# Softmax probabilities scaled in place by GpSimd, in place of reciprocals that are widened, transposed and multiplied in behind the values

## The chip, the cores and the metric

The kernel runs on 1 core of one Trainium2 chip. The metric is the device time of one execution in microseconds (us), shown as the median over the runs.

## The reference: what is computed

One layer with adaptive layer norm, over 16 batches of 256 tokens with 128 features. The first half (the "a" items below) is a single-head causal attention; the second half is a block with rotary grouped attention (16 query heads, 4 key/value heads, 64 dimensions each) and a mixture of 8 experts.

```python
h = _layernorm(x) * (1 + ca) + sa
x = x + ga * _L0_attn_ref(h, W, b)
h = _layernorm(x) * (1 + cb) + sb
x = x + gb * _L0_ffn_ref(h, ...)
# inside _L0_ffn_ref:
scores = jnp.einsum('btghk,bThk->bghtT', qg, k)
scores = jnp.where(mask, scores, -jnp.inf) / np.float32(np.sqrt(K))
p = jax.nn.softmax(scores, axis=-1)
out = jnp.einsum('bghtT,bThv->btghv', p, v).reshape(b, t, HQ * V)
return out @ wo
```

The change concerns the division of `softmax`: each row of exponentials is divided by its sum, either before the product with the values or behind it.

## The kernel before, in words

All data is float32. The batches go through a software pipeline that is written out by hand: for each engine a string (`PE_ORDER`, `DVE_ORDER`, `ACT_ORDER`, `POOL_ORDER`, `SP_ORDER`, lines 86 to 108) lists the items of one turn of the loop, here called a period. Each `<` moves an item one batch back and each `>` one batch on, and `work` (L114) turns a string into the engine's instruction stream. One period does the work of one batch, spread over about six batches that are in flight. Each engine works strictly in its own order and waits on semaphores. After the 16 batches comes the expert stage: 39 blocks of 128 rows go through the experts and are scattered to the output.

The rotary attention of one batch is cut into three units (`UNITS`, L77). Units 0 and 1 are the second half of the tokens (rows 128 to 255) with two groups of heads each, so 256 keys per row; unit 2 is the first half with all four groups and 128 keys per row. For a unit `u` and each key/value head `kv` the items are:

- `q_S` (PE, L588 to L605): mask and scores into the four banks `scores`. It waits for the exponentials of the unit before, since there is one set of banks.
- `q_m` (DVE, L1117): the negated row maximum. `q_e` (ACT, L815): the exponentials into `probs`, with their row sums in `psum_of`, one ACTIVATE for each group.
- `q_r` (DVE, L1127): the reciprocals `rden` of the sums.
- `q_T` (PE, L616 to L626): four 128x128 transposes of `probs` into a ring bank. `q_c` (ACT, L825): its copy to `probsT`.
- `q_x` (POOL, L958 to L967): `rden`, repeated 64 times along the free axis, into `widened`. `q_R` (PE, L627 to L634): four transposes of it. `q_b` (ACT, L832): the copy to `spread`. There are four such triples per batch, one each for units 0 and 1 and two for unit 2.
- `q_V` (PE, L635 to L650): the product with the values, transposed. `q_o` (DVE, L1140 and L1144): the product times `spread`, into `attnT`.
- `t_wo` (PE, L699): the output projection over `attnT`.

All these PE results except the scores go through a ring of four PSUM banks (`ring`), which `ring_uses` hands out in the order of `PE_ORDER`. GpSimd (POOL) also does the adds of the rotary embedding (`f_k`, `f_q0` to `f_q3`, L956), the reciprocal roots (L937, L939), the base rows (`t_base`, L974 to L984) and the scatter of rows (`s_send`, L992). In `DVE_ORDER` stand the two-input instructions of the layer norm (L1187, L1191) and of the rotary products (L1203, L1204).

## Time and profile before

| what | value |
| --- | --- |
| median of 3 runs | 708.91 us (708.11 to 711.63) |
| the profiled execution, its own time | 710.07 us |
| its span | 708.3 us |
| mean granted TensorE clock | 0.954 of full speed |
| busy PE / PEld / DVE / ACT / POOL | 636.7 / 515.1 / 532.9 / 473.3 / 328.1 us |

The span runs from the first to the last instruction of the program; the rest of the execution's own time lies around it. PE is TensorE's matmuls, PEld its weight loads (which run beside them), DVE is VectorE, ACT ScalarE, POOL GpSimd. The end of a matmul is modelled, so two neighbouring groups overlap in their durations; what a group costs in the stream is read from the start of one to the start of the next. The strings of digits give the busy share of 40 slices of 17.7 us, in tenths.

### The profile page before, as it was taken

The numbers are of one execution on the slowest core, as the hardware profiler recorded it, in microseconds if no ns is written. First come the engines' busy times: TensorE is split into PE (matmuls) and PEld (weight loads), VectorE is DVE, ScalarE is ACT, GpSimd is POOL, SyncE is SP. The second block draws the span as 40 slices with busy tenths as digits, with TensorE's granted clock in tenths as the row PEclk, the third lists the DMA queues.
The fourth block names the chain that finished last, engine by engine and source line by source line (L and its number), as shares of the span: only waits on it lengthen the run. The fifth ranks groups of instructions, "written<-read, shape, count | busy, mean of one in ns | idle before, by whom it ended". The sixth has DMA issues, their size and how long they took to land.

```text
span 708.3 us, 18774 instructions
## 1 busy us (share of the span) xinstructions
PE 636.7 (90%) x6009; PEld 515.1 (73%) x6009; DVE 532.9 (75%) x1661; ACT 473.3 (67%) x1760; POOL 328.1 (46%) x492
## 2 busy tenths in 40 slices
PE   4648899999999999999999999999999988619993
PEld 2536678787878787878787878787777866409993
DVE  4437776888888888888888888888887664466883
ACT  1325887777778786969687878787787766105552
POOL 1124352536463646464646455545364534322675
PEclk9769999999999999999999999999999999858997
DMA  6887300010101010101010101000010100027730
GB/s 178 275 325 283 116 2 20 1 29 10 50 16 43 24 35 25 35 25 35 25 34 25 35 29 30 31 8 31 7 34 1 34 18 25 29 61 194 214 96 8
DMA packets 36544, 44.18 MB, mean 62 GB/s; under 512 B 4390, under 2 KB 30194, under 8 KB 36448
## 3 DMA queue, kind: packets, MB, share of 16 engines
q1 hardware_dynamic: 33152, 35.74, 16.4%
q0 software_dynamic: 3296, 7.25, 2.8%
q8 instruction: 50, 0.82, 0.5%
q14 instruction: 46, 0.38, 0.2%
HBM read 20.88 MB, written 23.76 MB: 63 GB/s over the span
## 4 chain that ended last, share of the span: by engine, by line
PE 79%; DVE 5%; DMA 4%; issue 3%; POOL 3%; SPq 3%; ACT 3%; POOLq 0%; DVEq 0%; ACTq 0%
PE scores L602 13%; PE ring L625 12%; PE ring L648 11%; PE ring L573 10%; PE ring L699 8%; PE scores L755 4%; PE scores L596 4%; PE ring L633 4%; PE ring L763 2%; DMA x_in<-in_L_attn_x 2%; ACT probs L815 2%; PE ring L689 1%; PE ring L658 1%; POOL qT L956 1%; PE ring L670 1%
## 5 line engine op out<-in xcount | busy, mean ns | idle before, releaser
L815 ACT ACTIVATE probs<-scores,negmax 128x128 f32<-128x128 f32 (+1 forms) x512 | 209.1, 452 | 1.2 <-DVE negmax L1117 1.2
L1117 DVE TENSOR_REDUCE negmax<-scores 128x2 f32<-128x512 f32 (+1 forms) x192 | 121.7, 683 | 36.9 <-PE scores L602 35.7
L825 ACT COPY probsT<-ring 128x512 f32<-128x512 f32 x192 | 103.2, 591 | 61.2 <-PE ring L625 61.1
L956 POOL TENSOR_TENSOR qT<-turned 128x256 f32<-128x256 f32 x128 | 91.9, 739 | 79.1 <-DVE turned L1204 79.1
L815 ACT ACTIVATION_READ_ACCUMULATOR probs<-scores,negmax 128x1 f32 x512 | 121.7, 238 | 0.0
L625 PE MATMUL ring<-ident,probs 128*128 128x128 f32 x768 | 102.8, 276 | 4.7 <-ACT probs L815 3.5
L625 PEld LDWEIGHTS ring<-ident,probs 128*128 128x128 f32 x768 | 86.6, 142 | 22.3 <-issue 16.4
L602 PE MATMUL scores<-kT,qT 32*128 32x128 f32 (+1 forms) x2048 | 100.2, 338 | 0.0
L648 PE MATMUL ring<-probsT,vtok 128*64 128x256 f32 (+1 forms) x640 | 93.3, 429 | 0.0
L602 PEld LDWEIGHTS scores<-kT,qT 32*128 32x128 f32 x2048 | 81.1, 188 | 16.0 <-issue 13.5
L573 PE MATMUL ring<-xrT,wqkv_sb 128*128 128x256 f32 x320 | 85.9, 395 | 1.4 <-ACT probsA L851 1.4
L965 POOL COPY widened<-rden 128x512 f32<-128x512 f32 x64 | 39.2, 613 | 93.6 <-PE ring L633 52.1
L648 PEld LDWEIGHTS ring<-probsT,vtok 128*64 128x64 f32 x640 | 41.7, 136 | 35.8 <-issue 17.9
L1203 DVE TENSOR_TENSOR turned<-ring,rope 128x512 f32<-128x512 f32 x80 | 54.9, 686 | 13.9 <-PE ring L573 13.7
L573 PEld LDWEIGHTS ring<-xrT,wqkv_sb 128*128 128x128 f32 x320 | 56.5, 196 | 9.0 <-issue 2.3
L699 PE MATMUL ring<-wo_sb,attnT 128*128 128x128 f32 x512 | 61.4, 279 | 0.0
L699 PEld LDWEIGHTS ring<-wo_sb,attnT 128*128 128x128 f32 x512 | 60.1, 196 | 0.5 <-issue 0.4
L1204 DVE TENSOR_TENSOR turned<-ring,rope 128x512 f32<-128x512 f32 x80 | 54.3, 678 | 0.0
L1003 POOL DMA_INDIRECT out_dram<-qT,result_row x39 | 39.2, 1005 | 32.6 <-DVE result_row L1316 18.1
L755 PE MATMUL scores<-qT,probs 128*128 128x128 f32 x312 | 43.8, 286 | 0.0
L832 ACT COPY spread<-ring 128x512 f32<-128x512 f32 x64 | 38.0, 597 | 7.8 <-PE ring L633 7.8
L755 PEld LDWEIGHTS scores<-qT,probs 128*128 128x128 f32 x312 | 40.5, 203 | 0.0
(198 smaller groups left out, 1130.3 us busy)
## 6 DMA issues: line engine op xcount, KB each, us to landing
expert_rows<-zeros SPq DMA_DIRECT2D x4, 3104.0 KB, 16.3
h<-expert_rows SPq DMA_DIRECT2D x20, 194.0 KB, 2.7
base_all<-expert_rows SPq DMA_DIRECT2D x19, 194.0 KB, 2.9
mod_in<-modulation_rows SPq DMA_DIRECT2D x16, 192.0 KB, 3.3
w_sb<-in_L_ffn_w SPq DMA_DIRECT2D x24, 128.0 KB, 2.9
x_in<-in_L_attn_x SPq DMA_DIRECT2D x16, 128.0 KB, 2.2
xf<-modulation_rows SPq DMA_DIRECT2D x16, 128.0 KB, 4.8
out_dram<-xf SPq DMA_DIRECT2D x16, 128.0 KB, 1.9
```

The costliest lines, as they stand in the source:

```text
L573: last = mm(bank[:, m * T:(m + 1) * T], wqkv_sb[:, columns + m * P:columns + (m + 1) * P], xrT[:, :], start=True, stop=True)
L602: last = mm(scores[kv][:, m * nk:(m + 1) * nk], qT[k][rows, g, a, i * P:(i + 1) * P], kT[k][rows, a, 0:nk], start=False, stop=a == 1, skip ...
L625: last = tr(bank[:, at:at + P], probs[p][:, kv, first:first + P], ident[:, :])
L648: last = mm(bank[K * m:K * m + K, at:at + width], vtok[k][:, kt, kv, :], probsT[p][:, kv, kt * width:(kt + 1) * width], start=kt == 0, sto ...
L699: last = mm(bank[:, i * D:(i + 1) * D], attnT[k][:, ch, i * P:(i + 1) * P], wo_sb[:, ch, :], start=ch == 0, stop=ch == NCH - 1)
L755: last = mm(scores[j % DEEP][:, m * P:(m + 1) * P], we[j % WBUFS][:, m * P:(m + 1) * P], xbT[j % 2], start=True, stop=True)
L815: last = nc.scalar.activation(probs[p][:, kv, m * nk:(m + 1) * nk], scores[kv][:, m * nk:(m + 1) * nk], ACT.Exp, bias=negmax[p][:, kv, m:m ...
L825: emptied(nc.scalar.copy(probsT[unit(u, n)[1]][:, kv, :], bank_of(f"q_T{u}{kv}", n)[:, :]), f"q_T{u}{kv}", n)
L956: last = nc.gpsimd.tensor_tensor(dst[:, a, :], by_cos[:, a, :], by_sin[:, 1 - a, :], ALU.add)
L1117: v.tensor_reduce(negmax[p][:, kv, 0:len(groups)], scores[kv][:, :].rearrange("p (g t) -> p g t", g=len(groups)), AX_X, ALU.max, negate=Tr ...
L1203: tt(by_cos[:, :, :], both, rope[:, 0:1, :].to_broadcast([P, 2, T]), ALU.mult)
L1204: emptied(tt(by_sin[:, :, :], both, rope[:, 1:3, :], ALU.mult), item, n)
```

## The change

GpSimd multiplies the exponentials in place by their row's reciprocal (`q_n`: for each head `kv` one TENSOR_SCALAR for each group, 128x256 in units 0 and 1, 128x128 in unit 2, so 32 instructions per batch). The transposes `q_T` now wait for this scaling where they waited for the exponentials. `q_x`, `q_R` and `q_b` are gone with their tiles, and `q_o` copies the values where it multiplied them. The reciprocal waits for the scaling of the unit before the last in the place of the widening. The five order strings are written anew; of each a line or less stands here.

```diff
 UNITS = [(1, (0, 1)), (1, (2, 3)), (0, (0, 1, 2, 3))]
-
-SPREADS = ["0", "1", "20", "21"]
...
 PE_ORDER = """
-    q_T23<<< q_T21<<< q_T02<< q_R20<<< f_k<< q_R21<<< f_q0<< q_V21<<< q_V20<<< t_cum<<< f_q1<< q_T01<< q_T10<<
...
+    q_S0< q_T20<< q_T10<< t_xfT<< q_T23<< q_T12<< f_k< t_logits<< f_q0< q_T22<< a_sa f_q1< q_T21<< q_S1< q_V21<<
...
 POOL_ORDER = """
-    a_rms<< t_rms<< f_q3<< q_x21<< f_q2<< q_x20<< a_rstd> q_x0< a_rstd2< f_k< f_q0< s_send<< t_base<< q_x1<
-    f_q1<
+    q_n11<< q_n12<< q_n13<< a_rstd2< q_n10<< q_n20<< t_rms<< q_n23<< q_n22<< a_rstd> f_q3<< q_n21<< f_k<
+    s_send<< q_n01< q_n03< f_q0< a_rms< f_q1< q_n00< q_n02< f_q2< t_base<<
 """
 
 SP_ORDER = """
-    d_store<<<< d_gate<<< d_load>>>
+    d_load>>> d_store<<<< d_gate<<<
...
-WIDENED = places_in(POOL_ORDER, "q_x")
+NORMED = places_in(POOL_ORDER, "q_n")
...
-        rden = [sb(f"rden{k}", [P, 16]) for k in range(2)]
-        widened = [sb(f"widened{k}", [P, 512]) for k in range(2)]
+        rden = [sb(f"rden{k}", [P, HKV, 4]) for k in range(2)]
...
-        spread = [sb(f"spread{k}", [P, 512]) for k in range(2)]
...
-                    pe.wait_ge(s_exps, EXPS[f"q_e{u}{kv}", n])
+                    pe.wait_ge(s_normed, NORMED[f"q_n{u}{kv}", n])
...
-                elif item[0:3] == "q_R":
-                    u = int(item[3])
-                    i, groups = UNITS[u]
-                    number, p = unit(u, n)
-                    pe.wait_ge(s_wide, WIDENED["q_x" + item[3:], n])
-                    for m in range(4):
-                        last = tr(bank[:, m * P:(m + 1) * P], widened[SPREADS.index(item[3:]) % 2][:, m * P:(m + 1) * P],
-                                  ident[:, :])
...
-                elif item[0:3] == "q_b":
-                    part = "q_R" + item[3:]
-                    m = SPREADS.index(item[3:])
-                    taken(act, "q_V" + SPREADS[m - 2], n if m >= 2 else n - 1)
-                    made(act, part, n)
-                    emptied(nc.scalar.copy(spread[m % 2][:, :], bank_of(part, n)[:, :]), part, n)
...
-                elif item[0:3] == "q_x":
-
-                    u = int(item[3])
-                    m = SPREADS.index(item[3:])
-                    made(pool, "q_R" + SPREADS[m - 2], n if m >= 2 else n - 1)
+                elif item[0:3] == "q_n":
+                    u, kv = int(item[3]), int(item[4])
+                    i, groups = UNITS[u]
+                    p = unit(u, n)[1]
+                    nk = (i + 1) * P
                     pool.wait_ge(s_rden, RECIPROCALS[f"q_r{u}", n])
-                    first = 8 * int(item[4:] or 0)
-                    nc.gpsimd.tensor_copy(widened[m % 2][:, :].rearrange("p (c d) -> p c d", d=K),
-                                          rden[unit(u, n)[1]][:, first:first + 8].unsqueeze(2).to_broadcast([P, 8, K])
-                                          ).then_inc(s_wide, 1)
+                    for m in range(len(groups)):
+                        part = probs[p][:, kv, m * nk:(m + 1) * nk]
+                        last = nc.gpsimd.tensor_scalar(part, part, rden[p][:, kv, m:m + 1], None, ALU.mult)
+                    last.then_inc(s_normed, 1)
...
-                    wait(dve, s_wide, max(WIDENED[f"q_x{older}{half}", m] for half in halves(older)) if m >= 0 else 0)
+                    wait(dve, s_normed, max(NORMED[f"q_n{older}{kv}", m] for kv in range(HKV)) if m >= 0 else 0)
                     dve.wait_ge(s_exps, all_exps(u, n))
                     groups = len(UNITS[u][1])
-                    v.reciprocal(rden[p][:, 0:HKV * groups].rearrange("p (h g v) -> p h v g", h=2, v=2),
-                                 psum_of[p][:, :, 0:groups].rearrange("p (h v) g -> p h v g", h=2)).then_inc(s_rden, 1)
+                    v.reciprocal(rden[p][:, :, 0:groups], psum_of[p][:, :, 0:groups]).then_inc(s_rden, 1)
...
-                    over = spread[SPREADS.index(item[3:]) % 2][:, :]
                     made(dve, "t_wo0", n - 2)
-                    taken(dve, f"q_R{u}{half}", n)
                     made(dve, part, n)
...
-                        emptied(tt(to[:, :, groups[0]:groups[-1] + 1, :],
-                                   bank_of(part, n)[:, :].rearrange("p (v g t) -> p v g t", **shape),
-                                   over.rearrange("p (v g t) -> p v g t", **shape), ALU.mult), part, n)
+                        emptied(v.tensor_copy(to[:, :, groups[0]:groups[-1] + 1, :],
+                                              bank_of(part, n)[:, :].rearrange("p (v g t) -> p v g t", **shape)), part, n)
...
```

What moves is shown at two places. The first is GpSimd, where unit 2 of one batch follows unit 1 (`q_x21` and its like before, `q_n10` and `q_n20` now). Before:

```order
L965 COPY widened0<-rden1 128x512 [waits rden_ready,ring_full0]
L937 TENSOR_SCALAR var_eps<-mv 128x2 [waits var_ready]
L939 TENSOR_TENSOR rstd<-var_eps,small 128x2 [waits var_eps_ready]
L965 COPY widened0<-rden0 128x512 [waits rden_ready,ring_full3]
L937 TENSOR_SCALAR var2_eps<-mv2 128x2 [waits var2_ready]
L939 TENSOR_TENSOR rstd2<-var2_eps,small 128x2 [waits var2_eps_ready]
L956 TENSOR_TENSOR kT1<-turned10,turned11 128x256 [waits ring_free0,scores_full]
```

And now, where L948 is the scaling, L919 and L921 are the reciprocal roots and `ms3` belongs to `t_rms`:

```order
L919 TENSOR_SCALAR var2_eps<-mv2 128x2 [waits var2_ready]
L921 TENSOR_TENSOR rstd2<-var2_eps,small 128x2 [waits var2_eps_ready]
L948 TENSOR_SCALAR probs1<-probs1,rden1 128x256 [waits rden_ready]
L948 TENSOR_SCALAR probs1<-probs1,rden1 128x256
L948 TENSOR_SCALAR probs0<-probs0,rden0 128x128 [waits rden_ready]
L948 TENSOR_SCALAR probs0<-probs0,rden0 128x128 x3
L919 TENSOR_SCALAR ms3_eps<-ms3 128x2 [waits ms3_ready]
L921 TENSOR_TENSOR rms3<-ms3_eps,small 128x2 [waits ms3_eps_ready]
```

One copy of 512 elements for a half or a whole unit has become two instructions of 256 or four of 128 for each head, and `t_rms` stands between the first and the second head of unit 2.

The second place is PE, right behind the scores of unit 0. Before, a transpose of unit 1, one of `widened` and that of `xf`:

```order
L602 MATMUL scores3<-kT1,qT1 128x256
L625 MATMUL ring3<-ident,probs1 128x128 [waits exponentials_ready,ring_free3]
L625 MATMUL ring3<-ident,probs1 128x128 x3
L633 MATMUL ring0<-ident,widened1 128x128 [waits rden_widened,ring_free0]
L633 MATMUL ring0<-ident,widened1 128x128 x3
L706 MATMUL ring1<-ident,xf1 128x128 [waits xf_ready,ring_free1]
```

Now (L598 are the scores, L621 the transposes of `probs`, L694 that of `xf`):

```order
L598 MATMUL scores3<-kT1,qT1 128x256
L621 MATMUL ring3<-ident,probs0 128x128 [waits probs_scaled,ring_free3]
L621 MATMUL ring3<-ident,probs0 128x128 x3
L621 MATMUL ring0<-ident,probs1 128x128 [waits probs_scaled,ring_free0]
L621 MATMUL ring0<-ident,probs1 128x128 x3
L694 MATMUL ring1<-ident,xf1 128x128 [waits xf_ready,ring_free1]
```

The transposes of `widened` are gone, and the first head of unit 2 is transposed right behind the next batch's first scores, behind a wait on GpSimd.

## Rows read from the trace of the kernel before

**Rows 1.** page: busy time; 40 slices of PE; its clock

```profile
PE 636.7 (90%) x6009; PEld 515.1 (73%) x6009; DVE 532.9 (75%) x1661; ACT 473.3 (67%) x1760; POOL 328.1 (46%) x492
...
PE   4648899999999999999999999999999988619993
...
PEclk9769999999999999999999999999999999858997
```

**Rows 2.** windows, one period: us; busy PE, PEld, DVE, ACT, POOL; clock, DMA

```profile
303.43:337.93 34.50, 34.50 (x346) 27.68 (x344) 29.43 (x93) 27.10 (x102) 18.02 (x29) 1.00 0.10 31
sum 138.00, PE 138.00 PEld 110.62 DVE 117.10 ACT 108.27 POOL 71.92; mean PE 34.50 PEld 27.66 DVE 29.28 ACT 27.07 POOL 17.98
```

**Rows 3.** timeline of DVE: start, duration; MAX8 of batches 0, 1, 15

```profile
130.93 0.24 DVE L1229 MAX8 top<-logits 128x8 f32<-128x8 f32 x2
...
165.43 0.24 DVE L1229 MAX8 top<-logits 128x8 f32<-128x8 f32 x2
...
619.25 0.24 DVE L1229 MAX8 top<-logits 128x8 f32<-128x8 f32 x2
```

**Rows 4.** the page's chain of waits that ended last, by line

```profile
PE scores L602 13%; PE ring L625 12%; PE ring L648 11%; PE ring L573 10%; PE ring L699 8%; PE scores L755 4%; PE scores L596 4%; PE ring L633 4%; PE ring L763 2%; DMA x_in<-in_L_attn_x 2%; ACT probs L815 2%; PE ring L689 1%; PE ring L658 1%
```

**Rows 5.** timeline of PE in one period: start, duration

```profile
307.00 0.60 PE L633 MATMUL ring<-ident,widened 128*128 128x128 f32 x4
307.43 1.03 PE L573 MATMUL ring<-xrT,wqkv_sb 128*128 128x256 f32 x4
308.30 0.60 PE L633 MATMUL ring<-ident,widened 128*128 128x128 f32 x4
```

**Rows 6.** POOL groups, four periods: xcount, busy us, mean ns, idle before

```profile
L956 POOL TENSOR_TENSOR qT<-turned 128x256 f32<-128x256 f32 x32 | 23.0, 740 | 20.7 <-DVE turned L1204 20.7
L965 POOL COPY widened<-rden 128x512 f32<-128x512 f32 x16 | 9.8, 611 | 19.4 <-PE ring L633 12.4 <-DVE rden L1127 7.0
L992 POOL DMA_INDIRECT expert_rows<-xf,scatter_idx x8 | 8.4, 1056 | 1.9 <-issue 1.9
...
L939 POOL TENSOR_TENSOR rms<-ms_eps,small 128x2 f32<-128x2 f32 x8 | 5.7, 708 | 0.7
...
L974 POOL TENSOR_TENSOR base_tmp<-xf,drop_score 128x256 f32<-128x256 f32 x4 | 2.4, 610 | 6.9 <-DVE drop_score L1274 6.9
...
L937 POOL TENSOR_SCALAR var_eps<-mv 128x2 f32<-128x2 f32 x8 | 1.5, 193 | 0.7
```

**Rows 7.** single DVE lines, four periods: duration ns min/median/max

```profile
L1187 DVE SCALAR_TENSOR_TENSOR xn<-base_all,mv,mod_in x8: 299/525/752, 218.0 to 321.9; 128x128 f32<-128x128 f32 x8
...
L1191 DVE SCALAR_TENSOR_TENSOR h<-xn,rstd,mod_in x8: 699/758/817, 219.0 to 323.3; 128x128 f32<-128x128 f32 x8
```

**Rows 8.** timeline of DVE and POOL: start us, duration us, instruction

```profile
321.68 0.97 DVE L1187 SCALAR_TENSOR_TENSOR xn<-base_all,mv,mod_in 128x128 f32<-128x128 f32 x2
...
321.89 0.61 POOL L965 COPY widened<-rden 128x512 f32<-128x512 f32 x1 [1.75 <-DVE rden L1127]
...
322.47 1.50 POOL L956 TENSOR_TENSOR qT<-turned 128x256 f32<-128x256 f32 x2
...
322.68 1.44 DVE L1191 SCALAR_TENSOR_TENSOR h<-xn,rstd,mod_in 128x128 f32<-128x128 f32 x2
```

**Rows 9.** groups by line, engine DVE, four periods

```profile
L1117 DVE TENSOR_REDUCE negmax<-scores 128x4 f32<-128x512 f32 x16 | 10.3, 683 | 0.4
...
L1144 DVE TENSOR_TENSOR attnT<-ring,spread 128x512 f32<-128x512 f32 x8 | 5.5, 685 | 0.1
```

**Rows 10.** groups by line, engine ACT, four periods

```profile
L825 ACT COPY probsT<-ring 128x512 f32<-128x512 f32 x48 | 25.8, 591 | 11.0 <-PE ring L625 11.0
...
L832 ACT COPY spread<-ring 128x512 f32<-128x512 f32 x16 | 9.5, 596 | 2.2 <-PE ring L633 2.2
```

**Rows 11.** windows of 32 us at the end of the main stage

```profile
566.00:598.00 32.00, 28.43 (x280) 21.49 (x272) 18.11 (x60) 22.63 (x88) 10.84 (x16) 0.95 0.06 19
598.00:630.00 32.00, 13.91 (x105) 10.66 (x105) 18.71 (x94) 4.71 (x14) 13.49 (x19) 0.77 0.09 30
```

More of the change, by code:

```diff
@@ L90 @@
+    q_V1<< q_V20<< a_ta t_cum<< f_q2< q_T03< a_pva f_v< q_T01< f_q3< q_T02< q_T00< a_xnT> q_S2< q_V0< t_rank<<
+    a_va> t_wo1< t_wo0< q_T11< a_qk> f_xrT q_T13<
 """
 DVE_ORDER = """
-    f_q3<< q_m02< a_st> q_o1<< a_va a_sa t_logits<< t_top<< q_r0< q_m11< q_m10< q_m12< q_m13< f_k< f_q0< q_o21<<
-    q_o20<< t_cum<< a_xn> f_q1< t_keep<< t_score<< q_m21< t_rank<< q_m22< q_m23< q_m20< q_o0< q_r1< a_ln2< a_pva
-    f_q2< q_r2< t_wo< t_row<< a_x2 t_xf< q_m00 q_m03 q_m01
+    q_r2<<< a_ln2<< t_xf<<< q_m02<< q_m01<< q_m03<< q_m00<< f_k<< t_logits<<< f_q0<< t_top<<< q_r0<< a_sa<
@@ L359, in adaln_layer @@
         s_rden = sem("rden_ready")
-        s_wide = sem("rden_widened")
+        s_normed = sem("probs_scaled")
         s_var = sem("var_ready")
@@ L1139, in _ @@
                         shape = dict(v=2, g=len(groups))
-                        emptied(tt(to[:, :, groups[0]:groups[-1] + 1, :],
-                                   bank_of(part, n)[:, :].rearrange("p (v g t) -> p v g t", **shape),
-                                   over.rearrange("p (v g t) -> p v g t", **shape), ALU.mult), part, n)
-                    else:
-                        emptied(tt(to[:, int(half), :, :], bank_of(part, n)[:, :].rearrange("p (g t) -> p g t", t=P),
-                                   over.rearrange("p (g t) -> p g t", t=P), ALU.mult), part, n)
+                        emptied(v.tensor_copy(to[:, :, groups[0]:groups[-1] + 1, :],
+                                              bank_of(part, n)[:, :].rearrange("p (v g t) -> p v g t", **shape)), part, n)
+                    else:
+                        emptied(v.tensor_copy(to[:, int(half), :, :],
+                                              bank_of(part, n)[:, :].rearrange("p (g t) -> p g t", t=P)), part, n)
                 elif item == "a_st":
```

10 lines of the change are left out of this document (5 added, 5 removed).

## The prediction

> **What bounds the kernel now.** I read the page first, for the shares and the slices. PE is busy for 636.7 of 708.3 us, and from slice 6 to slice 32 it stands at 9 with a granted clock of 9, that is at its upper level of 2.4 GHz [rows 1]. The reader should see one long stage in which nothing but PE is full. The windows of single periods make this sharp: a period takes 34.50 us, PE is busy in all of it, DVE in 29.3, ACT in 27.1 and POOL in 18.0 [rows 2]. The timeline of DVE gives the cadence: MAX8 comes at 130.93 for batch 0 and at 165.43 for batch 1, again 34.50 us apart, and at 619.25 for batch 15 [rows 3]. The chain of waits says the same by line: the largest lines are all of PE, and the transposes of `widened` (L633) alone have 4% of the span on it, 28 us [rows 4]. So what PE does in the main stage is paid in full, and the other engines have slack: 5.2 us a period on DVE, 7.4 on ACT, 16.5 on POOL. The stage ends less full: in its last two windows of 32 us PE is busy for 28.4 and for 13.9 us [rows 11]. There the chain of one batch's steps decides.
>
> **What the change takes off PE.** A group of four transposes of `widened` costs what lies between its start and the next group's start: 307.00 to 307.43, so 0.43 us (its modelled duration of 0.60 overlaps the next) [rows 5]. Four groups per batch and 16 batches make 64 x 0.43 = 27.5 us, which fits the 28 us of the chain. At full load the period should fall by 4 x 0.43 = 1.7 us, to 32.8. The ring of banks is asked for four results fewer per period, which could spare waits, and the new order could cost some. I put both at nothing, since PE has no idle time to be won in rows 2, and allow 0.5 us a period either way, some 6.5 us over the 13 periods that the 27 full slices of 17.7 us hold.
>
> **What it takes off ACT.** Four copies of 596 ns per batch, 2.4 us a period [rows 10]. ACT has slack, so this is worth nothing by itself.
>
> **What it does on DVE.** The four multiplications of 685 ns behind the values become copies of the same 512 elements out of PSUM. No such copy is in the trace. The nearest row from below is the maximum, which reads one input of the same size and takes 683; from above it is the multiplication itself [rows 9]. I take 683: nothing gained, and under PE in any case. The reciprocal keeps its size and only writes in another order.
>
> **What it puts on GpSimd.** It loses four widening copies of 611 ns, 2.4 us a period, and keeps 18.0 - 2.4 = 15.5 us. It gains 16 multiplications of 128x256 and 16 of 128x128 by a scalar per row. The trace has none of that size. From below: a TENSOR_SCALAR of two elements costs 193 ns and the copy of 512 elements 611 [rows 6], so 0.82 ns an element with one streamed input, which gives 0.40 and 0.30 us. From above: an add of two tensors of 256 elements costs 740 ns [rows 6], which gives 0.74 and, for 128, 0.46 us. Between them stands L974, a multiplication of 256 elements by a value per row that is read as a second tensor: 610 ns, so 0.61 and 0.40. The scaling streams one tensor and takes its scalar once, as the copy streams one tensor, so I take the low end: 16 x 0.40 + 16 x 0.30 = 11.2 us. GpSimd is then busy for 15.5 + 11.2 = 26.7 of 32.8 us. It is no longer a quiet engine, yet it is not the bound: PE covers it, by 6 us. If that cover goes, each us beyond it is a us per period.
>
> The trace says of a one-input copy 611 ns for 512 elements. The GPSIMD Engine Reference of the Trainium skill (Performance versus the Vector engine) gives some 1.8 cycles an element as the best for an unrolled loop, 769 ns for 512 elements; for a copy the trace is below that. With its 1.8 cycles and 193 ns in front, an estimate, a scaling would cost 0.58 and 0.39 us, GpSimd would be busy for 31 us, and the sum below would come out 1.4 us later.
>
> **What it does to waits.** The first head's transpose of a unit could start as soon as that head's exponentials were there. Now it waits for all four heads, the reciprocal and the scaling. In the order of PE, T20 stands behind the next batch's first scores, 2.5 us after the last exponential of unit 2 that those scores wait for; the reciprocal and four scalings are 0.2 + 1.2 = 1.4 us. It fits. T23 comes 1.1 us later, and GpSimd puts `t_rms` (about 0.9 us) and 1.2 us of scaling in between: it fits barely. Behind these two stand all of PE's work and, through the ring, ACT's copies. For units 0 and 1 the distance in the order is 5 us or more. On GpSimd a scaling that waits for `q_r` has the rotary adds queued behind it, and DVE's next rotary product waits for those, having two buffers; the slack of 6 us a period pays for it. SP's queue now issues the load of x ahead of the store and the gate of the same turn; it loads three batches ahead, so nothing.
>
> **The end of the stage.** In the last two windows PE is not full. Four groups of batch 15 and two of batch 14 lie there and save nothing: 6 x 0.43 = 2.6 us given back. And the last unit's chain grows: sixteen scalings of 0.30 us in place of none, 4.8 us, with the transposes behind them. The expert stage is untouched.
>
> **Sum.** -27.5 + 2.6 + 4.8 = -20 us against the profiled execution's 710.07, so 690. That execution lies 1.2 us above the median, which I leave inside the range.
>
> **Rivals.**
>
> 1. **GpSimd comes close to the bound.** At the price of L974 a batch's scalings take 16 x 0.61 + 16 x 0.40 = 16.2 us, and GpSimd 31.7, with 1 us of gaps of its own that rows 6 show (the issue of its scatters alone 1.9 us in four periods). That is the period of 32.8, so no wait in its order is absorbed any more. With 0.8 us more per period and 1.6 on the last chain: 690 + 10.4 + 1.6 = 702. For it: the nearest multiplication has this price. Against it: that one streams two tensors.
>
> 2. **GpSimd becomes the bound; slower.** At the price of its two-tensor adds a batch's scalings take 16 x 0.74 + 16 x 0.46 = 19.2 us; GpSimd needs 34.8 + 1.0 = 35.8 us a period, 3.0 more than PE. 13 x 3.0 = 39, and 16 x 0.16 = 2.6 on the last chain: 732. It decides from about 18 us of scalings per batch, 0.69 and 0.43 us each, from where GpSimd's period passes 34.5. For it: nearly all of GpSimd's large instructions have this price, and none by a scalar is seen. Against it: the copy. The same page of the Trainium skill calls GpSimd the wrong choice for ordinary elementwise arithmetic; followed to the letter it speaks for this rival.
>
> 3. **DVE and GpSimd hold each other up.** L1187 takes 299 ns or 752 and L1191 never under 699, though both are of one size [rows 7]. The long ones start while a GpSimd instruction runs: the L1187 of 752 ns starts with the widening copy at 321.89 and the L1191 behind it beside the rotary adds at 322.47 [rows 8]. So a DVE instruction with two SBUF inputs is held until GpSimd's current one ends. With GpSimd busy for 81% of the period and not 52%, some 19 more such instructions per period could each wait half a scaling, 0.2 us: 3.8 us on DVE's 29.3, above the period of 32.8. With 1.2 us more a period the time is 706: no change. Against it: the scalings are half as long as the adds, so the waits already there shrink. The trace agrees here with the SBUF — State Buffer page of the Trainium skill (Who interferes with whom), which has the pair of ports that both engines share taken whole for an instruction.
>
> 4. **The waits eat the gain.** If PE stands before T20, T23 and their like for as long as the dropped groups took, 1.7 us a period, the time is 710 to 714. The order would have to be placed badly in every period; at 0.40 and 0.30 us it is not.
>
> **Chances and range.** The forecast has 0.60, rival 1 0.12, rival 2 0.12, rival 3 0.11 and rival 4 0.05. A measurement of this kernel can tell about 0.5% (3.5 us) from no change, so faster means under 705.4. The forecast, rival 1 and a third of rival 3 lie there: 0.76. The rest of rival 3 and half of rival 4 are no change, 0.11; the remainder is slower, 0.13. The range starts at 676: the full 27.5 us with no loss at the end is 683, less 6.5 for waits that vanish. It ends at 712, to take in rivals 1 and 3; rival 2 and little else is left out.
>
> **What would show it.** Right: MAX8 at full load 32.5 to 33.3 us apart, PE busy throughout, scalings of 0.35 to 0.45 and 0.25 to 0.35 us, GpSimd at 26 to 28 us a period, and a last batch that takes some 5 us longer from its exponentials to the projection. Wrong: scalings above 0.6 us; idle time of PE in full periods that ends with GpSimd; DVE busy for over 31 us a period with L1187, L1191 and the small two-input instructions stretched; copies behind the values that differ much from 683 ns.

## The result, and the profile after

The changed kernel takes 853.22 us (median of 4 runs, 850.97 to 854.39) beside 710.27 us of the kernel before (4 runs, 708.11 to 711.98): the ratio is 1.201, with a 95% interval of 1.196 to 1.206. It is slower by a fifth. The forecast of 690 and its range of 676 to 712 are both wrong. The profiled execution took 850.97 us, with a span of 849.1.

The head of its page, part 1, three of the strings of part 2 (a digit is the busy share of a slice of 21.2 us, in tenths), and the first line of part 4, the chain by engine:

```profile
PE 662.6 (78%) x5753; PEld 521.4 (61%) x5753; DVE 546.3 (64%) x1661; ACT 446.4 (53%) x1696; POOL 669.2 (79%) x940
...
PE   4777698988787878787888887888787878653994
...
POOL 1156979897979889898979798989898988932675
PEclk9999998988999999999999999999989997786998
...
POOL 61%; PE 21%; issue 8%; DVE 5%; ACT 1%; DMA 1%; SPq 1%; POOLq 0%; DVEq 0%; ACTq 0%
```

The nines of PE [rows 1] are sevens and eights now, POOL has taken their place, and the chain, which was PE's before [rows 4], is GpSimd's for 61% of the span. The costliest groups of the page (busy us, mean ns of one, idle time ahead and what ended it), then the same line with its two shapes apart, between 300 and 600 us:

```profile
L948 POOL TENSOR_SCALAR probs<-probs,rden 128x128 f32<-128x128 f32 (+1 forms) x512 | 383.1, 767 | 55.1 <-DVE rden L1109 54.8
...
L621 PE MATMUL ring<-ident,probs 128*128 128x128 f32 x768 | 129.6, 310 | 116.1 <-POOL probs L948 114.6
```

```profile
L948 POOL TENSOR_SCALAR probs<-probs,rden 128x256 f32<-128x256 f32 x112 | 102.0, 927 | 26.1 <-DVE rden L1109 25.9
L948 POOL TENSOR_SCALAR probs<-probs,rden 128x128 f32<-128x128 f32 x112 | 65.9, 607 | 0.0
```

This is most of the answer in two rows. A scaling takes 927 and 607 ns, not 400 and 300. A batch needs 16 x 0.927 + 16 x 0.607 = 24.5 us of them. The windows of two whole periods, from MAX8 to MAX8 on DVE (363.76, 408.12 and 452.48 us, so 44.36 us each, where the period before was 34.50 [rows 2, 3]), with all engines and then with L948 alone:

```profile
363.77:408.13 44.36, 36.43 (x328) 28.18 (x328) 30.50 (x93) 25.32 (x100) 39.27 (x57) 0.92 0.09 23
408.13:452.49 44.36, 36.45 (x328) 28.21 (x328) 30.48 (x93) 25.32 (x100) 39.26 (x57) 0.92 0.09 24
```

```profile
408.13:452.49 44.36, 23.98 (x33) 0.92 0.09 24
```

The columns are PE, PEld, DVE, ACT and POOL, then the granted clock. GpSimd is busy for 39.26 of 44.36 us, 23.98 of them scaling, so 15.3 with all its other work (15.5 in the prediction). DVE has 14 us to spare and ACT 19. The rest of GpSimd's period is one long wait and small gaps. Its timeline in the second of these windows:

```profile
413.03 3.63 POOL L948 TENSOR_SCALAR probs<-probs,rden 128x256 f32<-128x256 f32 x4
416.64 1.40 POOL L938 TENSOR_TENSOR qT<-turned 128x256 f32<-128x256 f32 x2
...
420.50 3.62 POOL L948 TENSOR_SCALAR probs<-probs,rden 128x256 f32<-128x256 f32 x4
424.10 1.42 POOL L938 TENSOR_TENSOR qT<-turned 128x256 f32<-128x256 f32 x2
...
427.76 0.72 POOL L966 TENSOR_TENSOR xf<-base_all,base_tmp 128x256 f32<-128x256 f32 x1
432.19 5.49 POOL L948 TENSOR_SCALAR probs<-probs,rden 128x256 f32<-128x256 f32 x6 [3.69 <-DVE rden L1109]
```

GpSimd stands for 3.69 us, until 432.19, for the reciprocal of the next unit. What holds that reciprocal up is an earlier scaling. The timeline of all engines shows the way round:

```profile
419.54 0.51 ACT L803 ACTIVATE probs<-scores,negmax 128x256 f32<-128x256 f32 x1
...
424.26 1.06 PE L621 MATMUL ring<-ident,probs 128*128 128x128 f32 x8 [3.32 <-POOL probs L948]
...
427.65 2.36 PE L598 MATMUL scores<-kT,qT 32*128 32x128 f32 x56
...
430.09 1.89 DVE L1099 TENSOR_REDUCE negmax<-scores 128x4 f32<-128x512 f32 x3 [4.54 <-PE scores L598]
...
431.89 0.19 DVE L1109 RECIPROCAL rden<-psum_of 128x8 f32<-128x8 f32 x1
```

PE stands 3.32 us for unit 0's last scalings, which end at 424.1. Only then come their transposes (`q_T02`, `q_T00`), and behind them in PE's order the scores of unit 2 (`q_S2`), on DVE three maxima of unit 2, and at 431.89 the reciprocal for which GpSimd waits. This reciprocal has 128x8 elements and the scalings behind it 128x256: it is unit 1's, `q_r1`. It needs nothing of the three maxima. Unit 1's last exponential is the first line above, over 11 us earlier; the reciprocal only stands behind the three in `DVE_ORDER`. Each period goes through this loop once: GpSimd, PE, DVE, GpSimd. So the period is not 39.3 us but 44.4. What an earlier reciprocal would give in this kernel was not tried.

Where the 140.8 us between the two spans (849.1 and 708.3) lie, by MAX8: the first comes at 144.8, not 130.9 (+13.9); the ten periods behind it take 440.8 us for 345.2 (+95.6); from the eleventh to the sixteenth 174.7 for 143.2 (+31.5); the expert stage behind it 88.8 for 89.0.

### The profile page after: what moved, and what is told of

The parts are those of the page before. It is cut to its first block, busy times and chain, and to the rows that moved or that the text cites. A ratio compares the mean times of both kernels' runs of the same rounds, so it can differ in the third digit from the quotient of the medians.

```text
span 849.1 us, 18450 instructions
## 1 busy us (share of the span) xinstructions
PE 662.6 (78%) x5753; PEld 521.4 (61%) x5753; DVE 546.3 (64%) x1661; ACT 446.4 (53%) x1696; POOL 669.2 (79%) x940
## 4 chain that ended last, share of the span: by engine, by line
POOL 61%; PE 21%; issue 8%; DVE 5%; ACT 1%; DMA 1%; SPq 1%; POOLq 0%; DVEq 0%; ACTq 0%
POOL probs L948 43%; POOL qT L938 7%; PE scores L598 5%; PE scores L743 3%; PE scores L592 3%; DVE negmax L1099 3%; PE ring L621 3%; POOL rms L921 3%; POOL kT L938 2%; POOL rstd L921 2%; POOL expert_rows L974 2%; PE ring L751 2%; PE ring L636 1%; PE ring L646 1%; POOL ms_eps L919 1%
## 5 line engine op out<-in xcount | busy, mean ns | idle before, releaser
L948 POOL TENSOR_SCALAR probs<-probs,rden 128x128 f32<-128x128 f32 (+1 forms) x512 | 383.1, 767 | 55.1 <-DVE rden L1109 54.8
L621 PE MATMUL ring<-ident,probs 128*128 128x128 f32 x768 | 129.6, 310 | 116.1 <-POOL probs L948 114.6
L813 ACT COPY probsT<-ring 128x512 f32<-128x512 f32 x192 | 113.0, 597 | 160.4 <-PE ring L621 160.2
L621 PEld LDWEIGHTS ring<-ident,probs 128*128 128x128 f32 x768 | 100.7, 160 | 147.8 <-issue 139.4
L598 PE MATMUL scores<-kT,qT 32*128 32x128 f32 (+1 forms) x2048 | 106.4, 355 | 0.0
L598 PEld LDWEIGHTS scores<-kT,qT 32*128 32x128 f32 x2048 | 88.1, 209 | 20.7 <-issue 18.3
L569 PE MATMUL ring<-xrT,wqkv_sb 128*128 128x256 f32 x320 | 95.5, 428 | 1.9 <-ACT qkA L825 1.3
L569 PEld LDWEIGHTS ring<-xrT,wqkv_sb 128*128 128x128 f32 x320 | 64.6, 219 | 10.2 <-ACT qkA L825 1.7
L1195 DVE SCALAR_TENSOR_TENSOR xf<-h,rms,g_bc 128x128 f32<-128x128 f32 x32 | 11.4, 395 | 61.3 <-POOL rms L921 61.3
L592 PE MATMUL scores<-mask_bf,ident_bf 128*128 128x256 bf16 (+1 forms) x192 | 44.6, 363 | 1.4 <-ACT probs L803 1.4
```

The costliest lines, as they stand in the source:

```text
L569: last = mm(bank[:, m * T:(m + 1) * T], wqkv_sb[:, columns + m * P:columns + (m + 1) * P], xrT[:, :], start=True, stop=True)
L592: mm(masked, ident_bf[:, :], mask_bf[:, :].unsqueeze(1).to_broadcast([P, 512 // nk, P]), start=True, stop=False, skip_group_check=True)
L598: last = mm(scores[kv][:, m * nk:(m + 1) * nk], qT[k][rows, g, a, i * P:(i + 1) * P], kT[k][rows, a, 0:nk], start=False, stop=a == 1, skip ...
L621: last = tr(bank[:, at:at + P], probs[p][:, kv, first:first + P], ident[:, :])
L813: emptied(nc.scalar.copy(probsT[unit(u, n)[1]][:, kv, :], bank_of(f"q_T{u}{kv}", n)[:, :]), f"q_T{u}{kv}", n)
L948: last = nc.gpsimd.tensor_scalar(part, part, rden[p][:, kv, m:m + 1], None, ALU.mult)
```

## The experiments

Their times stand beside runs of the kernel before on the same chip, whose medians were 708.9 to 711.1 us; the ratios are to these. A period is the distance of two MAX8 at full load.

### The operation by itself

`p1_alone` is the changed kernel with three turns of GpSimd instructions appended behind its last work, each waiting for the one before it, while nothing else runs (887.13 us).

```diff
+            by_row, gp = rden[0][:, 0, 0:1], nc.gpsimd
+            for turn in range(3):
+                for size in (128, 256, 512):
+                    z = zeros[:, 0:size]
+                    alone(gp.tensor_scalar(z, z, by_row, None, ALU.mult))
...
+                    alone(gp.tensor_scalar(z, z, 0.5, None, ALU.mult))
+                alone(gp.tensor_scalar(zeros[:, 256:512], zeros[:, 0:256], by_row, None, ALU.mult))
...
+                    alone(gp.tensor_tensor(z, z, by_row.to_broadcast([P, size]), ALU.mult))
+                alone(gp.tensor_tensor(zeros[:, 0:256], zeros[:, 0:256], zeros[:, 256:512], ALU.mult))
+                alone(gp.tensor_copy(zeros[:, 0:256], zeros[:, 256:512]))
```

> The changed kernel, with three turns of 12 GpSimd instructions appended behind its last scatter, each waiting for the one before it, while the other engines are idle; results unchanged. Price theory: the multiplication by a scalar per row has the price of the main stage here too, about 0.60 us for 128 elements and 0.92 for 256, with no VectorE beside it, and 1.55 for 512. Port theory (VectorE holds GpSimd up): alone it costs 0.30, 0.40 and 0.61. Where the cost sits: if it is the scalar read per row, the same with a constant costs 0.30 and 0.40; if it is the writing in place, the one that writes elsewhere is cheaper; if it is the operation, all forms of it cost the same. The same product written as two tensors, the second a broadcast: 0.40, 0.61 and 1.03 us.

Four of its lines, each with the shortest, the median and the longest duration in ns. In the first, second and fourth these are 128, 256 and 512 elements; the third is 256 elements written to another place:

```profile
L1002 POOL TENSOR_SCALAR zeros<-zeros,rden x9: 602/922/1562, 845.9 to 869.8; 128x128 f32<-128x128 f32 x3, 128x256 f32<-128x256 f32 x3, 128x512 f32<-128x512 f32 x3
...
L1005 POOL TENSOR_SCALAR zeros<-zeros x9: 527/847/1488, 849.3 to 873.0; 128x128 f32<-128x128 f32 x3, 128x256 f32<-128x256 f32 x3, 128x512 f32<-128x512 f32 x3
...
L1006 POOL TENSOR_SCALAR zeros<-zeros,rden x3: 922/922/922, 852.4 to 874.6; 128x256 f32<-128x256 f32 x3
...
L1009 POOL TENSOR_TENSOR zeros<-zeros,rden x9: 398/612/1039, 853.4 to 876.7; 128x128 f32<-128x128 f32 x3, 128x256 f32<-128x256 f32 x3, 128x512 f32<-128x512 f32 x3
```

With VectorE silent a TENSOR_SCALAR takes as long as in the kernel: no port is in it. Writing elsewhere changes nothing, and a constant in place of the row's scalar saves 75 ns at each size. The slope is (1562 - 602) / 384 = 2.5 ns an element. The same multiplication with the reciprocal read as a broadcast second tensor has (1039 - 398) / 384 = 1.67, and at 256 elements it takes 612 ns for 922. Two full tensors took 722 and a copy 396. So the form that streams less is the slower one, slower even than two full tensors.

The prediction cited the GPSIMD Engine Reference of the Trainium skill (Performance versus the Vector engine) for 1.8 cycles an element at best and took from it an estimate of 0.58 and 0.39 us; the same page of the Trainium skill (Engine selection) has one-input operations run at roughly line rate. For TENSOR_SCALAR the runs disagree with both, the estimate and the line rate: 922 and 602 ns. The copy is near the line rate: from 396 ns for 256 elements to 611 for 512 [rows 6] it takes 0.84 ns an element, 1.0 cycle at the 1.2 GHz that this page of the Trainium skill gives, an estimate. The 2.6 cycles for two inputs of this page of the Trainium skill, 555 ns for 256 elements at its 1.2 GHz, an estimate, with the 0.19 us in front that a two-element instruction shows, make 0.75: that agrees with 722.

### The rest of the change without its cost

`e3_two_elements` keeps every instruction, order and wait of the change and scales only the first two elements of each group; it leaves the division of the others out.

```diff
-                        part = probs[p][:, kv, m * nk:(m + 1) * nk]
+                        part = probs[p][:, kv, m * nk:m * nk + 2]
```

> Leaves out the scaling of all but the first two elements of each group, with all instructions, waits and orders of the changed kernel kept. Price theory: 32 instructions of 0.19 to 0.3 us make GpSimd 21 to 25 us a period, PE is the bound again, MAX8 32.5 to 33.3 us apart, 685 to 695 us. Theory of waits and order (the transposes that wait for all heads, the new order of GpSimd): the time stays above 710 us, with PE waiting for GpSimd though it is idle.

It takes 675.39 us, ratio 0.949 (0.944 to 0.955), with a period of 32.3. Windows of 300 to 500 us, of the kernel before, of the changed kernel and of this one, in that order:

```profile
300.00:500.00 200.00, 200.00 (x1998) 160.48 (x1998) 169.69 (x527) 156.32 (x595) 105.90 (x164) 1.00 0.09 28
```

```profile
300.00:500.00 200.00, 163.85 (x1459) 128.26 (x1461) 136.69 (x414) 115.70 (x450) 178.99 (x259) 0.92 0.09 23
```

```profile
300.00:500.00 200.00, 199.36 (x2062) 161.12 (x2063) 169.32 (x547) 152.57 (x615) 148.41 (x344) 1.00 0.11 27
```

This is 10 us less than the low end of what was expected. PE is full again. The whole 178 us between 853 and 675 hang on how many elements L948 scales, and the new orders and waits cost nothing that shows. Against the kernel before, its span is shorter by 7.0 us up to the first MAX8, by 21.7 in the ten full periods and by 6.4 from there to the last MAX8, and longer by 0.6 behind it.

`e5_before_without_path` is the kernel before, in its own orders, without `q_x`, `q_R` and `q_b`; `q_o` copies, and the division is left out.

```diff
-    q_T23<<< q_T21<<< q_T02<< q_R20<<< f_k<< q_R21<<< f_q0<< q_V21<<< q_V20<<< t_cum<<< f_q1<< q_T01<< q_T10<<
+    q_T23<<< q_T21<<< q_T02<< f_k<< f_q0<< q_V21<<< q_V20<<< t_cum<<< f_q1<< q_T01<< q_T10<<
...
-                        emptied(tt(to[:, :, groups[0]:groups[-1] + 1, :],
...
+                        emptied(v.tensor_copy(to[:, :, groups[0]:groups[-1] + 1, :],
```

> The kernel before, in its own orders, without the widening, the transposes of it, their copies and the multiplication behind the values (the values are copied), so the division is left out. If the gain of the two-element kernel (710.7 to 675.4) is that of the work taken off PE, most of it is here too: 27.5 us off PE, less 2.6 at the end, so 683 to 688 us and a period of 32.8. If the new orders made most of the gain, this one stays at 695 us or more.

679.78 us, ratio 0.956 (0.951 to 0.961), period 32.7. That is 3 us under the expectation's low end. The removal alone is worth 31 us, and the new orders some 4 more (675.4, period 32.3).

### The same scaling in another form

`e1_two_tensors` computes the same product with the reciprocal as a broadcast second tensor, one instruction for each group; `e2_one_per_head` does it with one instruction of 512 elements for each head, 12 in a batch in place of 32. Their edits, first of the one, then of the other:

```diff
-                        last = nc.gpsimd.tensor_scalar(part, part, rden[p][:, kv, m:m + 1], None, ALU.mult)
+                        last = nc.gpsimd.tensor_tensor(part, part, rden[p][:, kv, m:m + 1].to_broadcast([P, nk]), ALU.mult)
```

```diff
-                    for m in range(len(groups)):
-                        part = probs[p][:, kv, m * nk:(m + 1) * nk]
-                        last = nc.gpsimd.tensor_scalar(part, part, rden[p][:, kv, m:m + 1], None, ALU.mult)
-                    last.then_inc(s_normed, 1)
+                    part = probs[p][:, kv, :].rearrange("p (g t) -> p g t", t=nk)
+                    over = rden[p][:, kv, 0:len(groups)].unsqueeze(2).to_broadcast([P, len(groups), nk])
+                    nc.gpsimd.tensor_tensor(part, part, over, ALU.mult).then_inc(s_normed, 1)
```

> The same 32 products per batch as two-tensor instructions whose second input is the reciprocal as a broadcast, same orders and waits. Price theory: 0.61 and 0.40 us each, 16.2 us a batch in place of 24.5; GpSimd's period of 44.4 falls by about 8 us to 36, and the time to 735 to 755 us. Theory of waits and order: the fall is under half of that. If a product costs the 0.73 of the other two-tensor instructions, 19 us a batch: period 39, 780 us.

> One two-tensor instruction of 512 elements for each head with a broadcast reciprocal, 12 per batch in place of 32, same orders and waits. Price theory: 1.03 us each at the slope of the 610 ns row, 12.4 us a batch, GpSimd 28 us busy a period with 4.7 us of waits behind it, so about at PE's 32.8: 690 to 705 us. At the slope of the two full tensors, 1.3 us each: 15.6 us a batch, period 35 to 36, 730 us. Theory of waits and order: above 740 us in either case.

The first takes 700.19 us, ratio 0.984 (0.979 to 0.989), period 34.0. That is far below the 735 to 755 expected: 8.0 us less scaling took 10.4 us off the period, since the wait for the reciprocal, 18.5 us between 300 and 500 us in the changed kernel, fell to 1.2 us. The second takes 694.11 us, ratio 0.976 (0.971 to 0.981), period 33.3; it has the lowest median of the versions that compute all of the layer. The groups of L948 in the first:

```profile
L948 POOL TENSOR_TENSOR probs<-probs,rden 128x256 f32<-128x256 f32 x96 | 56.3, 618 | 1.3 <-DVE rden L1109 1.2
L948 POOL TENSOR_TENSOR probs<-probs,rden 128x128 f32<-128x128 f32 x96 | 36.7, 414 | 0.0
```

That is the price of rival 1 to 1% and 4%: 16 x 0.618 + 16 x 0.414 = 16.5 us a batch, and its time of 702 is 1.8 us off, though by two errors against each other: its base of 690 was too high and its surcharge too low (below). In the second, the groups of GpSimd and, below them, of DVE that tell (300 to 500 us), and the same DVE group in `e3_two_elements`:

```profile
L948 POOL TENSOR_TENSOR probs<-probs,rden 128x512 f32<-128x512 f32 x72 | 74.3, 1050 | 4.4 <-DVE rden L1108 4.4
...
L1194 DVE SCALAR_TENSOR_TENSOR xf<-h,rms,g_bc 128x128 f32<-128x128 f32 x12 | 13.0, 1120 | 1.9 <-POOL rms L921 1.9
```

```profile
L1195 DVE SCALAR_TENSOR_TENSOR xf<-h,rms,g_bc 128x128 f32<-128x128 f32 x12 | 3.8, 351 | 9.1 <-POOL rms L921 9.1
```

The scalings are 12 x 1.05 = 12.6 us a batch, little more than the 11.2 of the forecast, yet the time is 19 us above `e3_two_elements`. A new thing shows: the product into `xf` takes 1120 ns for 351. It is a DVE instruction with two inputs in SBUF that starts beside a scaling and ends with it. The next two lines show two such products beside two scalings in this kernel, the last two the same place in the changed kernel:

```profile
319.95 2.08 POOL L948 TENSOR_TENSOR probs<-probs,rden 128x512 f32<-128x512 f32 x2
320.02 2.16 DVE L1194 SCALAR_TENSOR_TENSOR xf<-h,rms,g_bc 128x128 f32<-128x128 f32 x2 [0.32 <-POOL rms L921]
```

```profile
443.95 1.24 POOL L948 TENSOR_SCALAR probs<-probs,rden 128x128 f32<-128x128 f32 x2
444.00 0.72 DVE L1195 SCALAR_TENSOR_TENSOR xf<-h,rms,g_bc 128x128 f32<-128x128 f32 x2 [3.48 <-POOL rms L921]
```

Beside the two-tensor form the pair of products takes 2.16 us, beside TENSOR_SCALAR only 0.72. In `e1_two_tensors`, beside two-tensor scalings of 414 ns, one product takes 479 ns; in the changed kernel, beside the longer TENSOR_SCALAR of 607, it takes 400. So the hold goes by the form of the GpSimd instruction and not by its length alone. DVE is busy for 183.46 of 200 us here, 30.5 in a period of 33.3, and for 169.32 in `e3_two_elements`, 27.3 in 32.3: 3.2 us a period more. And PE stands for it: in these 200 us it is idle for 5.3, of which 3.8 go to the transposes of `xf` (us in total, times, longest):

```profile
PE ring L694 <- DVE xf L1194: 3.8, 6, 1.5
```

Is it this hold, or GpSimd's length?

### The port by itself

`e8_no_port` leaves the scaling out and lets GpSimd do in its place, for each head, a power of three elements, which takes almost as long and reads almost nothing.

```diff
+                    base = small[:, C_TOKEN:C_TOKEN + 3]
+                    slot = 3 * (NORMED[item, n] % 32)
+                    nc.gpsimd.tensor_tensor(roots[:, slot:slot + 3], base, small[:, C_HALF:C_HALF + 1].to_broadcast([P, 3]),
+                                            ALU.pow).then_inc(s_normed, 1)
```

> Orders and waits of the changed kernel, with the scaling left out and in its place, for each head, one GpSimd power of three elements that touches SBUF for a moment only and takes 0.7 to 1.1 us. GpSimd is then about as long busy as with one product of 512 elements for each head (694 us, period 33.3), but holds the port pair for almost none of it. Port theory: VectorE's two-input instructions L1165, L1195 and L1052 fall back to 300 to 350 ns, its busy time a period falls from 30.5 to about 27.3 us, and the time to about that of the two-element kernel, 674 to 680 us. Theory of GpSimd's own length: it stays at 690 us or more.

672.97 us, ratio 0.946 (0.942 to 0.951), period 32.3. The same two groups:

```profile
L949 POOL TENSOR_TENSOR roots<-small 128x3 f32<-128x3 f32 x77 | 65.4, 863 | 10.8 <-DVE rden L1110 10.7
...
L1196 DVE SCALAR_TENSOR_TENSOR xf<-h,rms,g_bc 128x128 f32<-128x128 f32 x12 | 3.7, 348 | 5.6 <-POOL rms L922 5.6
```

GpSimd works for 12 x 0.863 = 10.4 us a batch, in single pieces almost as long as the scalings, and the time does not rise: 348 ns for the product, 673 us in all. PE has no wait for `xf` any more. The 2.2 us that GpSimd is shorter per batch than in the version with one instruction per head would lie inside its slack in a full period (it is busy there for 164.10 of 200 us). So in full periods the difference comes from DVE instructions held by GpSimd's two-tensor ones. Of the 24.3 us between the two spans, 3.6 lie ahead of the first MAX8, 9.7 in the ten full periods and 11.2 from there to the last MAX8. In this last stretch the engines are not full, the argument from slack does not hold, and what part of the 11.2 the shorter GpSimd instructions bring is open.

The SBUF — State Buffer page of the Trainium skill (Who interferes with whom) has the pair of ports that both engines share locked for a whole instruction. The 1120 ns beside a scaling of 1050 agree. The 348 ns beside a power of 863 do not, nor does the pair of 0.72 us beside TENSOR_SCALAR: there the measurement decides, and the hold is shorter than the GpSimd instruction or absent.

### How far GpSimd may go

`e7_half_scaled` scales half of each group with TENSOR_SCALAR and leaves the other half out.

```diff
-                        part = probs[p][:, kv, m * nk:(m + 1) * nk]
+                        part = probs[p][:, kv, m * nk:m * nk + nk // 2]
```

> The changed kernel with its own operation, but only the first half of each group scaled (leaves out the scaling of the other half): 32 instructions of 128 and 64 elements, 0.60 and 0.45 us, 16.8 us a batch, about what the two-tensor form costs for all elements (16.5). If GpSimd's time alone decides, the time is that of the two-tensor kernel, 698 to 706 us, period 34. If the one-scalar operation does some other harm, it is clearly slower than that.

717.65 us, ratio 1.009 (1.007 to 1.012), period 35.3: 12 us above the expectation's upper end. The scalings took 614 and 454 ns, 17.1 us a batch and only 0.6 more than in `e1_two_tensors`, yet the period is 1.3 us longer. PE's wait for the scalings between 300 and 500 us (us in total, times, longest), here and in `e1_two_tensors`:

```profile
PE ring L621 <- POOL probs L948: 11.4, 17, 1.0
```

```profile
PE ring L621 <- POOL probs L948: 6.2, 12, 0.9
```

The wait has almost doubled. At this load GpSimd seems to have no slack left, and a small step in its length to be felt more than once in the loop; this is argued and not shown, as no run tried its steps apart.

The period against the scalings of a batch, in us:

| kernel | scalings | period | time |
| --- | --- | --- | --- |
| `e3_two_elements` | 9.6 | 32.3 | 675 |
| `e8_no_port` | 10.4 | 32.3 | 673 |
| `e2_one_per_head` | 12.6 | 33.3 | 694 |
| `e1_two_tensors` | 16.5 | 34.0 | 700 |
| before | none | 34.5 | 710 |
| `e7_half_scaled` | 17.1 | 35.3 | 718 |
| the change | 24.5 | 44.4 | 853 |

### Part of the scaling on ACT

ACT has slack, so four kernels build on the version with one instruction per head and move heads of unit 1 to it. The first two do so in place:

```diff
-    q_e10<< f_v<< q_c01<< q_c02<< a_xr<< q_c00<< a_xnT q_e23<< q_e22<< q_e21<<
+    q_e10<< f_v<< q_c01<< q_c02<< a_xr<< q_c00<< a_xnT q_n11<< q_n13<< q_e23<< q_e22<< q_e21<<
...
+                        last = nc.scalar.activation(part, part, ACT.Identity, scale=rden[p][:, kv, m:m + 1])
```

> The kernel with one product of 512 elements for each head (694.1 us), in which ScalarE does two of unit 1's four heads (two ACTIVATE of 256 elements each, some 0.5 us), placed between its copy of unit 0's last head and the exponentials of unit 2, where it stands idle for up to 2.4 us. ScalarE has no port in common with VectorE. Port theory: GpSimd's products hold VectorE up less often, period 33.3 to 32.9 or less, 686 to 691 us. If what limits is the distance between the reciprocal and the transposes, or ScalarE gets in the way of the exponentials, 694 us or more.

> As the one with two heads on ScalarE, with all four heads of unit 1 there; the other two stand behind unit 2's exponentials, right ahead of the transposes that need them. Port theory: less again on GpSimd and VectorE, period 32.5 to 32.9, 682 to 690 us, if ScalarE is early enough; if the last two come late, PE waits for them and the time is above that of two heads.

Two heads: 734.44 us, ratio 1.034 (1.030 to 1.039), period 35.5. Four heads: 748.66 us, ratio 1.055 (1.049 to 1.060). Both lie far above what was expected. ACT's timeline in the first of them:

```profile
363.63 1.71 ACT L820 ACTIVATE probs<-probs,rden 128x256 f32<-128x256 f32 x4 [3.41 <-DVE rden L1124]
365.24 0.35 ACT L808 ACTIVATE probs<-scores,negmax 128x128 f32<-128x128 f32 x1
```

ACT stands for 3.41 us ahead of its scaling, since the reciprocal `q_r1` lies behind three maxima of unit 2 in DVE's order; and behind the scaling wait the exponentials of unit 2, on which PE's next scores depend. I had not looked at what is queued behind a waiting instruction. The other three move the reciprocal ahead of those maxima: with no head on ACT, with two and with four.

```diff
-    t_score<<< f_q3<< q_m23<< q_m22<< q_m21<< q_r1<< a_x2< t_rank<<< q_o0<< a_va q_m20<< t_row<<< t_wo<< a_st>
+    t_score<<< f_q3<< q_r1<< q_m23<< q_m22<< q_m21<< a_x2< t_rank<<< q_o0<< a_va q_m20<< t_row<<< t_wo<< a_st>
```

> The kernel with one product of 512 elements for each head (694.1 us), with VectorE's reciprocal of unit 1 moved from behind the maxima of unit 2 to ahead of them. Port theory: nothing on GpSimd or VectorE gets shorter, so 690 to 696 us, since GpSimd's wait for that reciprocal is only 0.7 us a period. If the lateness of the reciprocals were what limits the kernel, under 688 us.

> Two heads of unit 1 scaled by ScalarE as before (734.4 us), with the reciprocal of unit 1 ahead of the maxima of unit 2. If the 40 us were lost because ScalarE stood 3.4 us a period waiting for that reciprocal ahead of unit 2's exponentials, they come back whole, and the port theory's 684 to 691 us is seen. If ScalarE's two-head work itself is in the way, it stays above 700 us.

> All four heads of unit 1 on ScalarE (748.7 us), with the early reciprocal. If the last two heads, behind unit 2's exponentials, come in time for their transposes: 680 to 688 us. If they come late, PE waits for them and the time lies above that of two heads.

They take 698.73 us (ratio 0.985, 0.982 to 0.988), 697.59 (0.981, 0.979 to 0.984) and 705.28 (0.993, 0.990 to 0.996). With two heads on ACT the reciprocal's place alone is worth 37 us (734.4 to 697.6), so the wait explanation holds. The gain hoped for did not come, though: the three lie at 3 us above the expected range, between the two expected values, and above two heads, which was the case expected for late scalings. ACT's wait is shorter but not gone, and the product into `xf` is as long as ever. In the kernel with two heads and the early reciprocal, between 300 and 500 us, first from the waits, then from the groups of DVE:

```profile
ACT probs L820 <- DVE rden L1124: 7.0, 6, 1.7
```

```profile
L1210 DVE SCALAR_TENSOR_TENSOR xf<-h,rms,g_bc 128x128 f32<-128x128 f32 x12 | 13.0, 1119 | 1.9 <-POOL rms L936 1.9
```

The scaling that holds it is of another head, one that stayed on GpSimd. The early reciprocal without a head on ACT is some 5 us slower than `e2_one_per_head`. Most of it shows as the same wait of PE as above, 6.6 us for 3.8 in 200 us, so 0.5 us of the 0.7 that its period is longer (34.0 for 33.3):

```profile
PE ring L694 <- DVE xf L1194: 6.6, 6, 1.4
```

Why `xf` comes later there is open.

## Why the prediction was wrong

**The step that failed is the price of GpSimd's multiplication by a scalar per row.** The prediction took 0.40 and 0.30 us from the copy, "as the copy streams one tensor", and kept 0.74 and 0.46 as the upper end. Measured are 0.93 and 0.61: 24.5 us a batch for 11.2. The true price lay outside both ends, since the ends assumed that cost grows with the tensors that are streamed. `p1_alone` shows that it goes by the operation: TENSOR_SCALAR 922 ns, two full tensors 722, with a broadcast second one 612, a copy 396. No other row would have helped much. The one TENSOR_SCALAR seen [rows 6] had two elements, and two elements show what stands in front, not the slope.

**Rival 2 is what happened, at a higher price.** Its rule was: GpSimd's period is its other work, the scalings and 1.0 us of gaps. With the measured 24.5 that gives 15.5 + 24.5 + 1.0 = 41.0, and 690 + 13 x (41.0 - 32.8) + 16 x 0.31 = 802 us. Its point of decision, 18 us of scalings, was near: at 16.5 the kernel is still faster than before (ratio 0.984) and at 17.1 it is 1% slower. What the rule lacks is the other 3.4 us a period, up to 44.4: 13 x 3.4 = 44, which brings 802 to 846. That is the wait of 3.69 us for `rden` in the loop through PE and DVE. The 5 us that 846 lies under the profiled execution looks better than it is: the base of 690 was itself 15 us too high (below), so some 20 us are not in the rule. On waits the prediction looked at T20 and T23 and gave units 0 and 1 "5 us or more". The loop goes through unit 0: its last scalings, T02 and T00, the scores of unit 2, three maxima, and unit 1's reciprocal behind them. The prediction asked only whether each scaling fits, not what stands once it doesn't.

**What held.** The period without the cost, 32.8: 32.7 in `e5_before_without_path`. The copies behind the values, 683 ns taken: in the changed kernel

```profile
L1119 DVE COPY attnT<-ring 128x512 f32<-128x512 f32 x9 | 6.2, 686 | 0.5
```

GpSimd's other work: 15.5 taken, 15.3 seen. The expert stage: untouched. ACT's slack: it is busy for 25.3 of 44.4 us and on the chain for 1% (that its copies by themselves were worth nothing was not tried). Rival 4, the waits: refuted at short scalings by `e3_two_elements`.

**Terms that were off.** The removal was put at -27.5 + 2.6, since six groups in the drain were to save nothing. It is worth 31 us, and 35 with the new orders, because the stretches ahead of the first MAX8 and behind the eleventh gain as well (3.3 and 10.7 us in `e5_before_without_path`, 7.0 and 6.4 in `e3_two_elements`). With scalings as short as those of `e3_two_elements` (9.6 us a batch, near the 11.2 that the forecast took) the whole comes to 675, just under the low end of the range: the forecast's own case was sized 15 us too high. No run shows the 4.8 us for the last chain by themselves: from the eleventh MAX8 to the last, `e3_two_elements` with sixteen scalings of 0.30 us there takes 4.3 us more than `e5_before_without_path` with none, but its orders are others too. In the chances, the rest of rival 3 and half of rival 4 make 0.10 and not 0.11, which leaves 0.14 for slower.

**Rival 3** is real and was mis-sized in kind. With one two-tensor instruction per head it costs 3.2 us a period on DVE, of which 1.0 reaches the period; in all it is up to 21 us, of which the 9.7 of the ten full periods are shown. In the changed kernel the scalings themselves hold DVE little: the product into `xf` takes 400 ns there for 351. What shows most are two small DVE instructions behind MAX8, which took 0.19 and 0.17 us where GpSimd was quiet (at 761.3 us). In the period they fall beside the rotary adds of `f_k`, not beside a scaling:

```profile
L1215 DVE TENSOR_TENSOR picked<-small,idxf 128x32 f32<-128x32 f32 x5 | 3.4, 682 | 0.2
L1218 DVE CAST picked_bf<-picked 128x16 bf16<-128x16 f32 x5 | 3.2, 631 | 0.2
```

```profile
409.07 1.42 POOL L938 TENSOR_TENSOR kT<-turned 128x256 f32<-128x256 f32 x2
409.17 0.68 DVE L1215 TENSOR_TENSOR picked<-small,idxf 128x32 f32<-128x32 f32 x1
```

DVE has 14 us of slack there, so it decides nothing.

## What to carry to other kernels

Price an instruction by rows of the same operation at two sizes, not by how many tensors it streams; where there are none, let the upper bound lie above the dearest row seen, and give the rival that goes with it more weight. When work lands on an engine inside a loop of waits, add up the loop and not the engine's busy time alone: 24.5 us of scalings in place of 9.6 made the period 12.1 us longer (44.4 and 32.3), and in 3.7 us of it GpSimd only waited for its own result to come round. Look also for an instruction that is ready but stands behind others in its engine's order, as the reciprocal did. And before such a change is given up, the same arithmetic is worth trying in another form: here three lines turned 853 us into 694.

## What the runs showed of the hardware

- GpSimd's TENSOR_SCALAR in float32 costs 602, 922 and 1562 ns for 128, 256 and 512 elements per partition, some 0.28 us and 2.5 ns an element; TENSOR_TENSOR with a broadcast second input 398, 612 and 1039.
- One instruction of 512 elements over four scalars (1050 ns) costs less than four of 128 (4 x 414), but holds up a two-input DVE instruction for as long: 1120 ns for 351. Beside TENSOR_SCALAR of 607 ns the same instruction takes 400.
- A GpSimd power of three elements runs for 863 ns, and the two-input DVE instruction beside it takes its usual 348.
- TensorE's granted clock, 1.00 throughout the window before, is 0.92 in the changed kernel. In the period looked at it falls where PE has stood for GpSimd. Windows of 4 us in one period:

```profile
420.00:424.00 4.00, 0.94 (x5) 0.49 (x3) 3.62 (x19) 1.11 (x4) 4.00 (x5) 1.00 0.00 0
424.00:428.00 4.00, 3.74 (x30) 2.48 (x34) 1.51 (x5) 2.12 (x5) 3.76 (x7) 0.69 0.01 4
428.00:432.00 4.00, 4.00 (x78) 3.06 (x71) 1.91 (x5) 1.10 (x7) 0.49 (x1) 0.88 0.20 52
```

PE is busy for 0.94 us of the first, at the upper level of 2.4 GHz by its clock. A part of the next two runs at the lower level of 1.2, and there stand the transposes and scores on which GpSimd's wait of 3.69 us hangs. The clock that is missing, 4 x 0.31 + 4 x 0.12 = 1.7 us at the upper level, an estimate, may account for up to that much of the wait; it was not tried by itself.
